# Marks of segments in DRAM: one copy instead of one a head, fetched by eight transfers a group

**Trace summary.** One profiled execution on the slowest core, in us unless ns is written; L12 is line 12 of the kernel. 1 busy time (PEld: TensorE's weight loads), 2 busy tenths in 40 slices (PEclk: granted clock), 3 DMA queues, 4 the chain that ended last, 5 costly groups with the idle time before them and its releaser, 6 DMA issues. The chain is left out here.

```text
span 3015.5 us, 76219 instructions
## 1 busy us (share of the span) xinstructions
PE 2325.9 (77%) x15555; PEld 1923.7 (64%) x15556; DVE 2170.8 (72%) x6026; ACT 1172.4 (39%) x4767; POOL 2021.4 (67%) x2248
## 2 busy tenths in 40 slices
PE   6578878787888888857777777777777765499897
PEld 4466666676666676636666666666666645388786
DVE  7377878787778787727777877777777775766565
ACT  3244444444444444523333333333333344322222
POOL 4577777777777775467777777777777564166665
PEclk9799999999999899868998988998988867699999
DMA  8755655555555554146566556566555346545442
GB/s 255 208 165 157 171 153 172 164 164 161 171 155 170 163 164 116 54 139 178 156 178 172 166 176 179 155 178 176 166 168 172 108 132 212 134 148 162 125 121 89
DMA packets 295431, 478.77 MB, mean 159 GB/s; under 512 B 69780, under 2 KB 211500, under 8 KB 295364
## 3 DMA queue, kind: packets, MB, share of 16 engines
q0 software_dynamic: 96704, 287.77, 33.4%
q1 hardware_dynamic: 134340, 143.68, 16.6%
q10 hardware_dynamic: 64320, 46.56, 4.9%
HBM read 405.02 MB, written 74.87 MB: 159 GB/s over the span
## 5 line engine op out<-in xcount | busy, mean ns | idle before, releaser
L702 POOL DMA_INDIRECT e_rows<-table,e_idx x1664 | 1585.3, 953 | 566.2 <-issue 404.1
L1086 PE MATMUL e_ps_sum<-e_hot,e_msg 128*128 128x129 f32 x6656 | 1114.6, 305 | 271.5 <-DVE e_msg L743 213.9
L1086 PEld LDWEIGHTS e_ps_sum<-e_hot,e_msg 128*128 128x128 f32 x6656 | 915.5, 204 | 432.8 <-ACT parts L941 243.1
L940 ACT ACTIVATE acc<-e_ps_sum 128x256 f32 x1664 | 640.5, 385 | 1235.4 <-PE e_ps_sum L1086 1056.1
L743 DVE TENSOR_TENSOR e_msg<-e_rows,e_ps_pr 128x256 f32<-128x256 f32 x1664 | 653.9, 414 | 81.3 <-PE e_ps_sum L1086 12.8
L722 DVE TENSOR_TENSOR e_hot<-e_ps_pr,rel 128x512 f32<-128x512 f32 x416 | 285.1, 685 | 161.2 <-PE e_ps_sum L1086 156.2
L1068 PE MATMUL e_ps_al<-e_dst_score,e_hotT 128*128 x3328 | 297.4, 179 | 1.1 <-issue 0.7
L1068 PEld LDWEIGHTS e_ps_al<-e_dst_score,e_hotT 128*128 128x128 bf16 x3328 | 248.4, 99 | 58.1 <-issue 1.8
L941 ACT ACTIVATE parts<-e_ps_sum 128x4 f32 (+1 forms) x1664 | 279.7, 168 | 0.0
L1075 PE MATMUL e_ps_al<-ident,e_lr 128*128 128x128 f32 x104 | 38.2, 368 | 184.3 <-DVE e_lr L767 183.4
L2045 ACT ACTIVATE x_h<-x,eb 128x128 f32<-128x128 f32 x216 | 67.6, 364 | 270.2 <-PE x L2119 259.3
(11 more groups left out here) (322 smaller groups left out, 3413.4 us busy)
## 6 DMA issues: line engine op xcount, KB each, us to landing
e_relb<-rel_rows SPq DMA_DIRECT2D x104, 512.0 KB, 4.9
e_rows<-table,e_idx POOLq DMA_INDIRECT x1664
e_eattr<-in_edge_b SPq DMA_DIRECT2D x104, 128.0 KB
e_xT<-turned_x ACTq DMA_DIRECT2D x100, 128.0 KB
e_xr<-in_x ACTq DMA_DIRECT2D x100, 128.0 KB
table<-t_row SPq DMA_DIRECT2D x25, 276.0 KB, 3.7
table<-j_row SPq DMA_DIRECT2D x25, 276.0 KB, 2.5
e_mark<-marks SPq DMA_DIRECT2D x104, 64.5 KB
```

Source lines behind the costliest of these rows:

```text
L702: nc.gpsimd.indirect_dma_start(out=rows[q][:, k, :], out_offset=None, in_=table, in_offset=bass.IndirectOffsetOnAxis(ap=idx[:, q, k:k + 1] ...
L940: nc.scalar.activation(acc[:, :, bass.ds(at[k], P)], ps_sum[(k + q) % 3][:, :, 0:P], ACT.Copy).then_inc(s["window"], 1)
L1086: op = nc.tensor.matmul(ps_sum[(k + q) % 3][:, a, 0:WIN], msg[:, k % RM, a * P:a * P + P], hot[:, q, k, :], start=(a == 0), stop=True, ski ...
```

**Starting point.**

| What | Value |
|---|---|
| median of 3 runs | 3007.98 us |
| the profiled execution | 3017.41 us |
| its span | 3015.5 us |
| busy PE, DVE, POOL, ACT | 2325.9, 2170.8, 2021.4, 1172.4 us |
| moved by DMA | 478.77 MB, mean 159 GB/s |
| busy DMA share, 40 slices, in tenths | 8755655555555554146566556566555346545442 |

**Task.**

```python
xn = _layernorm(x)
x = x + gnn(xn) + mix(xn)          # two GAT convolutions of 8 heads; linear attention over all nodes
x = x + ffn(_layernorm(x))         # 6 experts, the best 2 of each node, weighted
```

```python
alpha = a_src[src] + a_dst[dst] + a_edge            # 8 heads an edge
alpha = leaky_relu(alpha, 0.2)
m = segment_max(alpha, dst)
ex = exp(alpha - m[dst])
denom = segment_sum(ex, dst)
alpha = ex / (denom[dst] + 1e-16)
out = segment_sum(xp[src] * alpha[:, :, None], dst)
```

**Change tried.**

`marks` loses its axis of heads, so it has one row of 516 bytes a tile. One store at chunk 11 takes the place of eight stores at chunks 11 to 14, and SP's wait at the end counts 3 stores instead of 10. The fetch of a group becomes eight transfers: the one for head h reads the group's 16 rows and writes them into partitions h, h + 8, h + 16 and so on. The wait in `highest` counts eight times 16 a group.

```diff
-        marks = nc.dram_tensor("marks", (NG, GT, H, 2 * WIN), BF16).ap()
+        marks = nc.dram_tensor("marks", (NG, GT, 2 * WIN), BF16).ap()
...
-                if 11 <= n < 15:
+                if n == 11:
 
                     sp.wait_ge(s["marks"], 1)
-                    for h in (2 * n - 22, 2 * n - 21):
-                        sp.dma_start(marks[:, :, h, :].rearrange("(r q) k e -> (q k) r e", q=4),
-                                     mk[:].rearrange("p r m e -> p r (m e)")).then_inc(s["stored"], 16)
+                    sp.dma_start(marks.rearrange("(r q) k e -> (q k) r e", q=4),
+                                 mk[:].rearrange("p r m e -> p r (m e)")).then_inc(s["stored"], 16)
...
-            sp.wait_ge(s["stored"], 16 * 10)
+            sp.wait_ge(s["stored"], 16 * 3)
...
-                sp.dma_start(mark[:, q], marks[bass.ds(g, 1)].rearrange("a k h e -> (a k h) e").rearrange("p (m e) -> p m e", m=2)
-                             ).then_inc(s[f"mark{q}"], 16)
+                for h in range(H):
+                    sp.dma_start(mark[h:P:H, q], marks[bass.ds(g, 1)].rearrange("a k e -> (a k) e").rearrange("p (m e) -> p m e", m=2)
+                                 ).then_inc(s[f"mark{q}"], 16)
...
-                vec.wait_ge(s[f"mark{q}"], 16 * i + 16)
+                vec.wait_ge(s[f"mark{q}"], 16 * H * i + 16 * H)
```

**Estimate beforehand.** Poor transfers that delay loads were taken to bound part of the first stage, GpSimd's gathers the edge stages. Stores -13.6 us and fetches +2 gave -11.6: median 3008.0 to 2996.4 us, range 2989 to 3003, to 3005 for 8 in 10.

**Outcome.** About level: a run takes 0.43% less time than it did.

| | before | changed |
|---|---|---|
| median, runs on one chip | 3007.98 us | 2997.49 us |
| ratio to before, 95% interval | | 0.9957 [0.9943, 0.9971] |
| the profiled execution | 3017.41 us | 3004.90 us |
| its span | 3015.5 us | 3003.0 us |
| moved by DMA | 478.77 MB | 475.82 MB |

The changed kernel is faster by 0.43%, 0.29 to 0.57%; of 3008 us that is 12.9 us, 8.7 to 17.1. The quotient of the two medians alone would be 0.9965, 10.5 us, which lies inside the interval. A second series of runs, on another occasion, gave the same ratio, 0.9957 [0.9942, 0.9973].

What follows compares the result with a forecast made beforehand.

Steps and rivals of the forecast that it cites:

- 2.9 us of engine time: First stage, 54 to 88 us: each of eight stores of marks takes 2.9 us of the DMA engines, seven 20.2.
- sum of 13.6 us: First stage: chunks 14 to 21 and one store take 22.5 us instead of 36.1, so it gets 13.6 us shorter.
- What is late next: First stage without the seven stores: loads and the engines' rhythm together give 2.8 us a chunk, 19.6 for seven.
- near 300: Sign of being right: the DMA engines move near 300 GB/s after 58 us, in the first stage.
- The landing: Edge stages: eight fetches land in 4.7 to 14 us, under the 16.7 before the first scan; no cost.
- The issue: SP's queue, edge stages: seven more fetches a group at 0.333 us each, 2.3 us, hidden in SP's waits for scores.
- +2 us for GpSimd's stops: Edge stages: seven more transfers beside the gathers change the long stops, 67 us in all, by +2 us.
- the estimated 19: Edge stages: 67 us of GpSimd's longer stops, at 3.45 us above the usual gap, are about 19 stops.
- The first, 3.89 us a chunk: First stage: stores were in the way of little, chunks fall back to 3.89 us; -4 us, 3004 us; chance 0.15.
- The second: Edge stages: SP's burst lengthens GpSimd's gathers, 34 us in all, 3030 us; chance 0.07.
- The third, the fetches one after another: Edge stages: eight fetches run serially, each with its whole landing; at 3.7 us each +936, 3932 us; chance 0.02.

**Why the prediction was right, and where it was not.**

**The direction and the size.** Forecast 2996.4 us, -11.6; measured 2997.5, -10.5 by the medians, with a ratio that stands for -12.9. Eight stores with the split fetch, 1.0005, and the same split fetch with one store, 0.9957, show that the stores carry the gain.

**What a store takes.** The 2.9 us of engine time were taken from a stretch in which the stage stood still; on the path a store cost 1.8 us, 12.7 / 7, where the first gathers behind the 12.7 differ by up to 2.5 us. The sum of 13.6 us was near the 14.7 of the two profiles and the 12.7 of the means, since it was not made of seven stores but of the time of seven chunks.

**What is late next.** This step missed. I took loads and the engines' rhythm to share 2.8 us a chunk, and a store's 2.9 us beside, 22.5 us; it came to 22.9, but made up otherwise. The chunks ran at 17.5 / 7 = 2.5 us, no load was late among them, so the one store that stays cost nothing there, and 5.4 us were VectorE's waits for TensorE's products, the larger of them at chunk 17, which no row of before shows: there the load was later still. The DMA engines moved 258 GB/s at 0.80, not the near 300 that the prediction wanted as a sign; with no load late among these chunks they were not the limit there. That this term came out was luck: 2.1 us too much for the chunks and 2.9 for the store met the 5.4 that were left out.

**The fetches.** The landing was right: the first scan of marks waited for TensorE, not for a transfer. The issue was mis-sized: 0.54 us instead of 0.333, a burst of 4 to 6 us instead of 2.7. It changed nothing, as SP's waiting was the cover, and 1380 us of it are left. The +2 us for GpSimd's stops cannot be confirmed: the stops, 14 and not the estimated 19, were 47.6 us before, 50.6 and 37.9 in two profiles of the changed kernel; the time gives +1.5, -2.4 to +5.1.

**The rivals.** The first, 3.89 us a chunk, fell: 3.3 with the new waits. The second fell: the gathers' mean is 953 ns as before, even with sixteen transfers. The third, the fetches one after another, fell: a group takes what it took. The Trainium skill (DMA: Bandwidth & Descriptors, Rules for kernel authors) tells to make many small transfers one large one. The runs go with it only for the smallest: sixteen of 8 rows, 4 KB each, gave 0.9998 where eight gave 0.9957, at a lower clock; for eight instead of one no cost could be measured, and the single fetch was not faster.

**What to carry to other kernels.**

Where a stage's waits are for loads while the DMA engines are full and the rate is low, look for traffic that can be left out or, with less certainty here, written in longer pieces; moving it to another queue helped little. A copy for each reader in DRAM costs stores, and reading one copy several times can be free if the reads have time; but try the form, as sixteen transfers of half the size were not free here. When one engine's idle time by one cause grows, see whether its sum grows too. When a wait is taken away, look for the one that it hid, and don't expect the next one to be worth its length.

**What was not expected of the hardware.**

A fetch of 16 rows took 0.54 us to issue on SP's queue, more than one of 128 rows, 0.33; the single fetch with a source that repeats its rows took 0.56:

```profile
L673 SPq DMA_DIRECT2D e_mark<-marks x104: 547/561/614, 114.9 to 2339.7; - x104
```

GpSimd stood still ahead of every 112th gather, 2.3 to 5.4 us at a time, in every profile of every kernel, and the length of these 14 stops is most of the difference between the edge stages of the changed kernel's two profiles, some 13 us of 17.

And a burst on SP's queue shows in what ends ScalarE's idle time: 60 to 77 us of it are put down to issue in the four profiles with one transfer a group, 97 to 110 in the six with eight, 168 and 266 in the two with sixteen, at a sum that stays.
